# Four result buffers in the expert-slot loop, the last own tile combined in other buffers, and one routing piece split in two

## The chip, the cores and the metric

The kernel runs on one core of a Trainium2 chip. The metric is the device time of one execution in microseconds (us). The kernel before took 1072.61 us, the median of three runs (1068.24 to 1075.55).

TensorE (PE) multiplies and transposes, VectorE (DVE) and ScalarE (ACT) evacuate and combine, GpSimd (POOL) issues the indirect DMAs and SyncE (SP) most of the others. The engines run their own instruction streams in order and wait for each other by semaphores. 16 DMA engines move the data.

## The reference

Two mixture-of-experts layers follow each other on 4 x 1024 tokens of 512 numbers, and the result is added to the input.

```python
# layer 1 ("cond"): 8 experts of 256 columns, 2 chosen per token, plus a shared expert of 512
scores = softmax((x @ wt.T + repeat(g @ wg.T)) / 2)
topk_w, topk_idx = top_k(scores, 2);  topk_w /= topk_w.sum(-1)
y = sum_k topk_w[k] * (leaky(x @ w_gate[e_k]) * (x @ w_up[e_k])) @ w_down[e_k]
y = y + (leaky(x @ sw_gate) * (x @ sw_up)) @ sw_down
# layer 2 ("ffn"): 8 experts, 2 chosen per token
logits = y @ Wg.T
topw, sel = top_k(logits, 2);  topw = softmax(topw)
z = sum_k topw[k] * (y @ We[e_k].T + be[e_k])
out = x + z
```

## The kernel before

Tokens are handled in 32 tiles of 128 rows. Rows that chose an expert are gathered into "slots" of 128 rows that all belong to one expert. Layer 1 has 71 slots over all tokens. Layer 2 is done in two passes, one over each half of the tokens (n = 1 and n = 2), with 39 slots each (`NF`).

Products are taken at higher precision by splitting both operands into a high part (copied by ACT) and a low part (subtracted by DVE), and by adding three products. So a slot of layer 2 costs PE four transposes and 12 matmuls of 512 columns.

**The middle stage.** While the routing of the first half is worked out, the own tiles 16 to 31 are finished one by one. For tile j POOL gathers the two expert rows of each token into `o_z` (`gather_own`), DVE adds them, weighted, to the shared expert's result in PSUM (`combine_own`, result `o_y`), SP stores `o_y` to `y_rows` (`store_own`), and PE transposes `o_y` for the router scores. There is one `o_z` and one `o_y`, so POOL's gather for the last tile (NT - 1 = 31) waits until tile 30 has been combined. In between the weights of layer 2 are loaded in 32 quarters, transposed by PE (`turn_we`), copied by ACT and split by DVE (`we_low`). The last 12 quarters are the loop over `WE_LAST`; before its index 7 DVE combines tile 31. Behind the store of tile 31 SP issues the load of the 2 MB `bias`.

**A pass of layer 2.** In step s PE first transposes slot s + 1 (`turn_ffn`), then multiplies slot s (`multiply`). ACT and DVE make the high and the low part of slot s + 1 (`ffn_hi`, `rows_lo`), in two buffers `rows_T`. DVE adds the bias of the slot's expert to the product in PSUM and writes `res` (`add_bias`). POOL scatters `res` to `z_rows` in DRAM (`scatter_z`, line 942) and gathers a later slot into one of four `slot_rows` (`gather_ffn`, line 845). POOL's written order is gather of slot g + 4, then scatter of slot g. `res` has two buffers, so `add_bias` of slot s waits until the scatter of slot s - 2 has landed. DVE's written order is `rows_lo(s + 1)`, in the first 32 steps of pass 1 perhaps a piece of the routing of the second half, then `add_bias(s)`. The routing has nine pieces (`route(2, part)`), one behind every third step from s = 2 on; part 3 falls in s = 11.

In pass 2 the outputs of the first half are made beside the slots: for each of 16 tiles SP loads the tile of x and its two `z_rows`, DVE combines them (`output`, lines 2057 and 2060), SP stores the result. After the last slot the second half's 16 outputs are made by loads, two DVE operations and a store each, once the last scatters have landed.

DVE's wait for a result buffer, as the kernel before has it:

```python
if not first:
    dve.wait_ge(res_stored[n][b % 2], turns(s - 2, b % 2))
elif n == 2:
    last = NF + s - 2
    dve.wait_ge(res_stored[1][last % 2], turns(last, last % 2))
tt(res[:, pair(n, b), :], ps_o[pair(n, b)], bias[...], ALU.add).then_inc(res_ready[n], 1)
```

Of the kernel before, what the change touches and what calls it, by code (L numbers as in the profile page):

```python
# [25 lines left out]
ALU = mybir.AluOpType  # L26
# [16 lines left out]
def moe_kernel(nc, x, cond, wt, wg, w_gate, w_up, w_down, sw_gate, sw_up, sw_down, Wg, We, be, out):  # L43
# [55 lines left out]
    with ExitStack() as ctx:  # L99
# [326 lines left out]
        res_stored = [sems(f"res_stored{n}_", 2) for n in range(3)]  # L426
# [109 lines left out]
        def pair(n, b):  # L536
            return ring(n, b) % 2

# [25 lines left out]
        def _(sp):  # L564
# [168 lines left out]
            store_own(NT - 1)  # L733
# [35 lines left out]
            for b in range(2):  # L769
                sp.wait_ge(res_stored[1][b], all_turns(NF, b))  # L770
# [14 lines left out]
            for b in range(2):  # L785
                sp.wait_ge(res_stored[2][b], all_turns(NF, b))
# [13 lines left out]
        def _(pool):  # L800
# [118 lines left out]
            run(pool, gather_own, j, NT - 1 - (NT - 1 - j) % 2, 2)  # L919
            for j in range(NT - 1 - (NT - 1 - j) % 2, NT):  # L920
                gather_own(j, j % 2, last=j == NT - 1)
# [16 lines left out]
            def scatter_z(g):  # L938
# [5 lines left out]
                    in_=res[:, pair(n, s % ROWS_RING), :], in_offset=None).then_inc(res_stored[n][s % 2], 16)  # L944
# [13 lines left out]
        def _(pe):  # L958
# [240 lines left out]
            def turn_own(n, j):  # L1199
                pe.wait_ge(o_y_done, j - HALF + 1)  # L1200
                pe.wait_ge(y_copied, n)
                turn(ps_yT, o_y).then_inc(y_turned, 1)
# [90 lines left out]
            for k, q in enumerate(WE_LAST):  # L1293
# [4 lines left out]
                if k == 9:  # L1298
                    pe.wait_ge(o_scored, HALF - 1)
                    turn_own(n + 1, NT - 1)  # L1300
# [315 lines left out]
        def _(dve):  # L1616
# [102 lines left out]
            def route(n, part):  # L1719
                if not 0 <= part < R_PARTS[n]:  # L1720
                    return
# [58 lines left out]
                elif part == 3:  # L1780
# [18 lines left out]
                    after(tt(r.a[:, :, :], r.a[:, :, :], r.end[:, 3, :].unsqueeze(1).to_broadcast(shape), ALU.add))  # L1799
                    for k in range(TOP):  # L1800
# [161 lines left out]

            def we_low(q):
# [48 lines left out]
            for k, q in enumerate(WE_LAST):  # L2012
                if k == 7:
                    combine_own(NT - 1, (NT - 1) % 2, NT - 1)
# [3 lines left out]
            def add_bias(n, s, b, first=False):  # L2018
                e = dve.value_load(expert[n][0:1, bass.ds(s, 1)], min_val=0, max_val=E - 1)
                dve.wait_ge(out_done[n], s + 1)  # L2020
                if not first:
                    dve.wait_ge(res_stored[n][b % 2], turns(s - 2, b % 2))
                elif n == 2:
                    last = NF + s - 2
                    dve.wait_ge(res_stored[1][last % 2], turns(last, last % 2))
                tt(res[:, pair(n, b), :], ps_o[pair(n, b)], bias[:, bass.ds(e, 1), :].rearrange("p a n -> p (a n)"),  # L2026
# [11 lines left out]
            dve.wait_ge(o_stored, 16 * HALF)  # L2038
# [70 lines left out]
```

## Time and profile before

| What | Before |
| --- | --- |
| median of the runs | 1072.61 us |
| lowest and highest of the runs | 1068.24, 1075.55 us |
| the profiled execution | 1074.81 us |
| its span, first to last instruction | 1073.1 us |
| PE busy in the span | 998.7 us (93%) |
| DVE, POOL, ACT busy | 616.8, 329.6, 310.5 us |
| DMA, mean over the span | 210 GB/s |
| mean granted clock of TensorE | 0.974 |

Times in the trace are microseconds from the start of the span. A row of the timeline gives the start, the duration, the engine, the line of the program, the operation, what it writes and reads, how many instructions were merged in it, and in brackets the idle time of the engine before it and what ended that idle time. "issue" stands for a wait that nothing in the profile explains. PEld is TensorE's weight load, which runs beside the matmuls. The granted clock is 1.00 at 2.4 GHz and 0.50 at 1.2 GHz.

### The profile page before, as it was taken

What the parts mean: (1) busy time and instruction counts of PE and PEld (TensorE: products, weight loads), DVE (VectorE), ACT (ScalarE), POOL (GpSimd) and SP (SyncE); (2) the same over time, 40 slices, a digit from 0 to 9 for tenths busy, and PEclk for the clock granted to TensorE, in tenths of its full rate; (3) what the DMA queues carried; (4) which work ended last, traced back from release to release, by engine and by line L of the source; (5) the groups of instructions that cost most, each with busy time, mean ns of one, the idle gap of its engine ahead of it and who ended that gap; (6) DMA issues with size and microseconds to landing.
All of it is one profiled execution on the core that took longest, in us unless ns stands there. A gap on an engine that the chain in (4) does not pass through costs nothing.

```text
span 1073.1 us, 17783 instructions
## 1 busy us (share of the span) xinstructions
PE 998.7 (93%) x4720; PEld 767.7 (72%) x4721; DVE 616.8 (57%) x1017; ACT 310.5 (29%) x588; POOL 329.6 (31%) x378
## 2 busy tenths in 40 slices
PE   7999999799999999999999999999799999998940
PEld 6788888566666666666578888888677887776830
DVE  5767644655555555555465545766565644555637
ACT  4412225333333333333422223333211111111100
POOL 0000023332333333000055421113355565555610
PEclk9999999899999999999999999999999999999975
DMA  9711256889787877533478873544554466888689
GB/s 326 255 48 40 79 196 214 271 267 279 238 256 234 246 243 243 169 117 111 143 244 267 260 230 103 158 133 132 201 167 145 150 196 227 294 305 298 208 315 380
DMA packets 143559, 225.10 MB, mean 210 GB/s; under 512 B 14856, under 2 KB 75784, under 8 KB 143384
## 3 DMA queue, kind: packets, MB, share of 16 engines
q1 hardware_dynamic: 112496, 123.77, 34.4%
q0 software_dynamic: 28944, 97.01, 28.4%
q10 hardware_dynamic: 2072, 3.71, 1.1%
q8 instruction: 27, 0.44, 0.2%
q14 instruction: 20, 0.16, 0.0%
HBM read 145.79 MB, written 78.64 MB: 209 GB/s over the span
## 4 chain that ended last, share of the span: by engine, by line
PE 79%; DMA 11%; DVE 4%; issue 2%; POOL 1%; ACT 1%; DVEq 0%; SPq 0%; ACTq 0%; POOLq 0%
PE ps_gu L1046 34%; PE ps_o L1046 16%; PE ps_o L1143 11%; DMA z_rows<-res,z_index 5%; PE ps_hT L961 2%; DMA last_z<-z_rows 2%; PE ps_o L1094 2%; PE ps_gu L961 2%; PE ps_yT L961 2%; PE ps_xT L961 1%; DMA slot_rows<-y_rows,idx 1%; PE ps_o L993 1%; PE ps_r L1183 1%; PE ps_r L1021 1%; PE ps_yT L1183 1%
## 5 line engine op out<-in xcount | busy, mean ns | idle before, releaser
L1046 PE MATMUL ps_o<-ffn_w,rows_T 128*128 x936 | 239.0, 405 | 7.8 <-DVE rows_T L1841 4.5
L1046 PE MATMUL ps_gu<-gu_w,rows_T 128*128 x852 | 240.5, 431 | 1.8 <-DVE rows_T L1841 1.3
L1046 PEld LDWEIGHTS ps_gu<-gu_w,rows_T 128*128 128x128 f32 x852 | 162.4, 191 | 68.1 <-issue 35.1
L1046 PEld LDWEIGHTS ps_o<-ffn_w,rows_T 128*128 128x128 f32 x936 | 171.7, 190 | 46.5 <-issue 10.8
L845 POOL DMA_INDIRECT gather_ring<-in_x,idx x71 | 72.3, 1018 | 289.2 <-DMA x_slots<-gather_ring 175.8
L1143 PE MATMUL ps_o<-down_w,hid_T 128*128 x284 | 133.8, 594 | 1.1 <-ACT hid_T L1358 0.6
L1841 DVE TENSOR_TENSOR rows_T<-ps_xT,rows_T 128x512 fp32r<-128x512 f32 x126 | 86.7, 688 | 71.1 <-ACT rows_T L1358 71.1
L2026 DVE TENSOR_TENSOR res<-ps_o,bias 128x512 f32<-128x512 f32 x78 | 53.9, 691 | 104.8 <-PE ps_o L1046 57.9
L1358 ACT ACTIVATE rows_T<-ps_xT 128x512 fp32r<-128x512 f32 x126 | 75.8, 602 | 115.3 <-PE ps_xT L961 109.2
L942 POOL DMA_INDIRECT z_rows<-res,z_index x78 | 77.4, 992 | 101.7 <-DVE res L2026 91.7
L1046 PE MATMUL ps_gu<-sh_w,rows_T 128*128 128x512 f32 x384 | 100.2, 408 | 1.2 <-ACT rows_T L1358 0.7
L1046 PE MATMUL ps_gu<-x_T,sh_w 128*128 128x512 f32 x384 | 91.1, 391 | 0.0
L845 POOL DMA_INDIRECT slot_rows<-y_rows,idx x78 | 79.6, 1020 | 30.5 <-issue 21.9
L1046 PEld LDWEIGHTS ps_gu<-x_T,sh_w 128*128 128x128 f32 x384 | 71.6, 188 | 15.0
L1046 PEld LDWEIGHTS ps_gu<-sh_w,rows_T 128*128 128x128 f32 x384 | 70.6, 192 | 16.1 <-ACT rows_T L1358 0.9
L1901 DVE STREAM_TRANSPOSE ps_xT<-rows 128x512 f32<-128x512 f32 x71 | 78.7, 1108 | 5.5 <-DMA rows<-x_slots 1.8
L1907 DVE TENSOR_TENSOR leak<-leak,ps_gu 128x256 f32<-128x256 f32 x71 | 29.9, 421 | 80.4 <-ACT leak L1463 80.4
L1143 PEld LDWEIGHTS ps_o<-down_w,hid_T 128*128 128x128 f32 x284 | 48.5, 191 | 36.1 <-issue 36.1
L866 POOL COPY cols<-pos 128x2 uint32 (+1 forms) x16 | 3.0, 186 | 197.3 <-DMA cond_slots<-res 102.8
L1358 ACT ACTIVATE hid_T<-ps_hT 128x256 f32<-128x256 f32 x71 | 27.3, 384 | 110.7 <-PE ps_o L1143 110.3
L1463 ACT ACTIVATE leak<-ps_gu 128x256 f32<-128x256 f32 x71 | 27.2, 383 | 101.8 <-PE ps_gu L1046 99.4
L1358 ACT ACTIVATE rows_T<-ps_gu 128x512 fp32r<-128x512 f32 x39 | 23.3, 598 | 111.2 <-PE ps_gu L961 111.2
(197 smaller groups left out, 1255.4 us busy)
## 6 DMA issues: line engine op xcount, KB each, us to landing
rows<-x_slots SPq DMA_DIRECT2D x284, 64.0 KB
cond_slots<-res SPq DMA_DIRECT2D x71, 256.0 KB
x_slots<-gather_ring POOLq DMA_DIRECT2D x35, 512.0 KB, 5.5
we_raw<-in_L_ffn_We SPq DMA_DIRECT2D x32, 256.0 KB, 4.1
fin_z<-z_rows SPq DMA_DIRECT2D x16, 512.0 KB, 6.4
last_z<-z_rows SPq DMA_DIRECT2D x16, 512.0 KB, 7.0
x_in<-in_x SPq DMA_DIRECT2D x7, 1024.0 KB, 8.1
gu_raw<-in_L_cond_w_gate SPq DMA_DIRECT2D x8, 512.0 KB, 3.9
```

The lines of the kernel that those rows point to most:

```text
L845: nc.gpsimd.indirect_dma_start(out=dst, out_offset=None, in_=src, in_offset=bass.IndirectOffsetOnAxis(ap=column, axis=0)).then_inc(done, 16)
L942: nc.gpsimd.indirect_dma_start(out=z_rows[n - 1], out_offset=bass.IndirectOffsetOnAxis(ap=z_index[n][:, s:s + 1], axis=0), in_=res[:, pair ...
L961: ins = pe.transpose(dst[:, c * P:(c + 1) * P], src[:, c * P:(c + 1) * P], ident[:, :])
L1046: ins = pe.matmul(dst, lhs(l, c), rhs(r, c), start=n == 0, stop=n == len(steps) - 1)
L1094: ins = pe.matmul(ps_p[t], rows_T[:, u % 2, l, t, :], sh_w[:, 2, r, m, :], start=m + n == 0, stop=m == KC - 1 and n == len(PASSES) - 1)
L1143: ins = pe.matmul(ps_o[b], hid_T[:, 0, c, :], down_w[:, bass.ds(e, 1), c, :].rearrange("p a n -> p (a n)"), start=c == 0, stop=c == MC - 1)
L1358: return nc.scalar.activation(dst, src, ACT.Copy)
L1463: nc.scalar.activation(leak[:, :], ps_gu[b][:, 0:M], ACT.Copy, scale=LEAKY_SLOPE).then_inc(leak_done, 1)
L1841: return tt(buf[:, 1, :, :].rearrange("p c n -> p (c n)"), bank, buf[:, 0, :, :].rearrange("p c n -> p (c n)").bitcast(F32), ALU.subtract)
L1901: nc.vector.transpose(ps_xT.rearrange("p (c g i) -> p c g i", c=KC, g=P // QUARTER), rows[:, b, :].rearrange("p (g j c) -> p c g j", g=P / ...
L1907: tt(leak[:, :], leak[:, :], ps_gu[b][:, 0:M], ALU.max).then_inc(max_done, 1)
L2026: tt(res[:, pair(n, b), :], ps_o[pair(n, b)], bias[:, bass.ds(e, 1), :].rearrange("p a n -> p (a n)"), ALU.add).then_inc(res_ready[n], 1)
```

## The change

Three edits.

1. **Result buffers.** In layer 2 the results go round four buffers: the two of `res` and the two of `rows`, an input buffer of the earlier stages. The scatter of slot number g (counted through both passes) reports to its buffer's own semaphore `z_stored[g % 4]`, and `add_bias` waits for the scatter of slot g - 4. SP's waits for the end of a pass are rewritten for the four semaphores.
2. **Tile 31.** POOL gathers its two rows into `c_p` (free since the 16 tiles of the first half were combined) with no wait for tile 30. DVE combines it into `c_y[:, 0]` before index 3 of the `WE_LAST` loop, not 7. SP stores from there, PE transposes from there.
3. **Routing part 3.** `route` takes a function `mid` and calls it halfway through part 3. In step s = 11 that function does `add_bias(11)` and `rows_lo(13)`, which stood behind the whole part.

```diff
-        res_stored = [sems(f"res_stored{n}_", 2) for n in range(3)]
+        res_stored = [sems("res_stored0_", 2)]
+        z_stored = sems("z_stored", ROWS_RING)
+        z_bank = [res[:, 0, :], res[:, 1, :], rows[:, 0, :], rows[:, 1, :]]
+        def z_count(g, b):
+            return (g - b) * (16 // ROWS_RING) + 16
@@ SP
-            store_own(NT - 1)
+            sp.wait_ge(o_y_done, HALF)
+            sp.dma_start(y_rows[1][(HALF - 1) * P:HALF * P, :], c_y[:, 0, :]).then_inc(o_stored, 16)
-            for b in range(2):
-                sp.wait_ge(res_stored[1][b], all_turns(NF, b))
+            for g in range(NF - ROWS_RING, NF):
+                sp.wait_ge(z_stored[g % ROWS_RING], z_count(g, g % ROWS_RING))
@@ POOL
-            for j in range(NT - 1 - (NT - 1 - j) % 2, NT):
-                gather_own(j, j % 2, last=j == NT - 1)
+            for j in range(pairs_end, NT - 1):
+                gather_own(j, j % 2)
+            pool.wait_ge(o_col_copied, HALF)
+            pool.wait_ge(c_y_done, HALF)
+            for k in range(TOP):
+                gather_by(own_col[:, (NT - 1) % 2, k:k + 1], c_p[:, k, :], cond_out, c_gathered[0])
-                    in_=res[:, pair(n, s % ROWS_RING), :], in_offset=None).then_inc(res_stored[n][s % 2], 16)
+                    in_=z_bank[g % ROWS_RING], in_offset=None).then_inc(z_stored[g % ROWS_RING], 16)
@@ PE
-                    turn_own(n + 1, NT - 1)
+                    turn_own(n + 1, NT - 1, last=True)      # transposes c_y[:, 0, :]
@@ DVE, route part 3
                     after(tt(r.a[:, :, :], r.a[:, :, :], r.end[:, 3, :].unsqueeze(1).to_broadcast(shape), ALU.add))
+                    if mid:
+                        mid()
                     for k in range(TOP):
@@ DVE
+            def combine_last(b):
+                dve.wait_ge(c_gathered[0], TOP * all_turns(HALF, 0) + 32)
+                dve.wait_ge(s_p_done, NT)
+                dve.wait_ge(c_stored[0], all_turns(HALF, 0))
+                stt(out=c_y[:, 0, :], in0=c_p[:, 0, :], scalar=share[0][:, 0, NT - 1:NT],
+                    in1=ps_o[b], op0=ALU.mult, op1=ALU.add).then_inc(o_half, 1)
+                dve.wait_ge(o_half, HALF)
+                stt(out=c_y[:, 0, :], in0=c_p[:, 1, :], scalar=share[0][:, 1, NT - 1:NT],
+                    in1=c_y[:, 0, :], op0=ALU.mult, op1=ALU.add).then_inc(o_y_done, 1)
-                if k == 7:
-                    combine_own(NT - 1, (NT - 1) % 2, NT - 1)
+                if k == 3:
+                    combine_last((NT - 1) % 2)
                 we_low(q)
-                if not first:
-                    dve.wait_ge(res_stored[n][b % 2], turns(s - 2, b % 2))
-                elif n == 2:
-                    last = NF + s - 2
-                    dve.wait_ge(res_stored[1][last % 2], turns(last, last % 2))
-                tt(res[:, pair(n, b), :], ps_o[pair(n, b)], bias[...],
+                place = ring(n, b)
+                if not first:
+                    dve.wait_ge(z_stored[place], z_count((n - 1) * NF + s - ROWS_RING, place))
+                tt(z_bank[place], ps_o[pair(n, b)], bias[...],
                    ALU.add).then_inc(res_ready[n], 1)
+            def next_rows(s):
+                return lambda: (add_bias(1, s, s % ROWS_RING, first=s < ROWS_RING),
+                                rows_lo(1, s + 2, (s + 2) % ROWS_RING))
             for s in range(FFN_REST):
-                rows_lo(1, s + 1, (s + 1) % ROWS_RING)
-                route(2, route_beside(s))
-                add_bias(1, s, s % ROWS_RING, first=s < 2)
+                if lowered < s + 1:
+                    rows_lo(1, s + 1, (s + 1) % ROWS_RING)
+                    lowered = s + 1
+                if route_beside(s) == 3:
+                    route(2, 3, mid=next_rows(s))
+                    lowered = s + 2
+                else:
+                    route(2, route_beside(s))
+                    add_bias(1, s, s % ROWS_RING, first=s < ROWS_RING)
```

## Rows read from the trace of the kernel before

**Rows 1.** Windows: stretch, its length, busy time per engine, clock, DMA share, GB/s.
```profile
776.00:900.00 124.00, 121.68 (x618) 99.93 (x616) 68.89 (x144) 21.97 (x38) 72.70 (x74) 1.00 0.50 164
...
934.00:994.00 60.00, 56.68 (x275) 45.21 (x274) 34.10 (x51) 10.17 (x17) 35.01 (x34) 1.00 0.89 302
...
1038.00:1074.00 36.00, 0.00 (x0) 0.00 (x0) 23.78 (x32) 0.00 (x0) 0.00 (x0) 0.50 0.94 350
```

**Rows 2.** Waits from 900 to 1040: who for whom, total, times, longest.
```profile
DVE res L2026 <- DMA z_rows<-res,z_index: 36.2, 16, 4.3
...
PEld ps_xT L961 <- DMA slot_rows<-y_rows,idx: 5.9, 4, 2.1
```

**Rows 3.** Timeline of the end of the middle stage and of the first slots.
```profile
744.80 0.94 POOL L845 DMA_INDIRECT o_z<-cond_slots,cols  x1 [4.49 <-DVE o_y L1960]
...
749.41 0.69 DVE L1966 TENSOR_TENSOR ffn_w<-ps_hT,ffn_w 128x512 fp32r<-128x512 f32 x1 [0.46 <-ACT ffn_w L1358]
...
752.93 0.75 DVE L1960 SCALAR_TENSOR_TENSOR o_y<-o_z,share,o_y 128x512 f32<-128x512 f32 x1
...
759.15 3.07 PE L1046 MATMUL ps_o<-ffn_w,rows_T 128*128 x12 [0.42 <-issue]
...
764.00 0.69 DVE L1841 TENSOR_TENSOR rows_T<-ps_gu,rows_T 128x512 fp32r<-128x512 f32 x1 [5.40 <-DMA bias<-in_L_ffn_be]
...
764.93 4.61 PE L1046 MATMUL ps_o<-ffn_w,rows_T 128*128 x12 [2.28 <-DVE rows_T L1841]
...
769.74 3.04 PE L1046 MATMUL ps_o<-ffn_w,rows_T 128*128 x12
```

**Rows 4.** The chain that ended last: start, duration, what.
```profile
754.09 9.88 DMA bias<-in_L_ffn_be
```

**Rows 5.** Windows of 2 us around the load of the bias.
```profile
752.00:754.00 2.00, 0.29 (x3) 0.25 (x3) 1.97 (x4) 0.71 (x2) 0.00 (x0) 1.00 1.04 357
...
766.00:768.00 2.00, 2.00 (x6) 1.61 (x5) 0.32 (x1) 0.00 (x0) 1.69 (x2) 0.50 0.23 86
```

**Rows 6.** Timeline around routing part 3 in pass 1.
```profile
802.96 3.04 PE L1046 MATMUL ps_o<-ffn_w,rows_T 128*128 x12
...
803.33 0.29 DVE L1799 TENSOR_TENSOR r_a<-r_a,r_end 128x128 f32<-128x128 f32 x1
...
806.58 0.69 DVE L2026 TENSOR_TENSOR res<-ps_o,bias 128x512 f32<-128x512 f32 x1 [0.84 <-PE ps_o L1046]
...
808.11 3.07 PE L1046 MATMUL ps_o<-ffn_w,rows_T 128*128 x12 [1.67 <-DVE rows_T L1841]
```

**Rows 7.** Timeline of pass 2: multiplies, two gathers, one transpose that waits.
```profile
896.16 3.04 PE L1046 MATMUL ps_o<-ffn_w,rows_T 128*128 x12
...
899.40 3.04 PE L1046 MATMUL ps_o<-ffn_w,rows_T 128*128 x12
...
901.61 0.97 POOL L845 DMA_INDIRECT slot_rows<-y_rows,idx  x1 [0.30 <-issue]
...
913.93 3.05 PE L1046 MATMUL ps_o<-ffn_w,rows_T 128*128 x12
...
917.92 0.97 POOL L845 DMA_INDIRECT slot_rows<-y_rows,idx  x1 [0.30 <-issue]
...
925.38 0.42 PEld L961 LDWEIGHTS ps_xT<-ident,slot_rows 128*128 128x128 f32 x4 [2.12 <-DMA slot_rows<-y_rows,idx]
...
1025.82 5.88 PE L1046 MATMUL ps_o<-ffn_w,rows_T 128*128 x24 [0.23 <-issue]
```

**Rows 8.** The tile slot_rows from 900 to 1035: its gathers' time to landing.
```profile
DMA to landing us min/median/max: 3.1/5.2/7.9
```

**Rows 9.** Page, queues: packets, MB, share of 16 engines.
```profile
q0 software_dynamic: 28944, 97.01, 28.4%
```

**Rows 10.** Timeline of the end of pass 2.
```profile
1034.14 0.69 DVE L2026 TENSOR_TENSOR res<-ps_o,bias 128x512 f32<-128x512 f32 x1 [2.35 <-DMA z_rows<-res,z_index]
...
1037.85 4.11 SPq L790 DMA_DIRECT2D last_z<-z_rows  x5
```

More of the change, by code:

```diff
@@ L784, in _ @@
                              ).then_inc(f_x_loaded[k % FD], 16)
-            for b in range(2):
-                sp.wait_ge(res_stored[2][b], all_turns(NF, b))
+            for g in range(2 * NF - ROWS_RING, 2 * NF):
+                sp.wait_ge(z_stored[g % ROWS_RING], z_count(g, g % ROWS_RING))
             for k in range(HALF):
@@ L918, in _ @@
             j = HALF + Y_STEPS - OWN_LAG
-            run(pool, gather_own, j, NT - 1 - (NT - 1 - j) % 2, 2)
-            for j in range(NT - 1 - (NT - 1 - j) % 2, NT):
-                gather_own(j, j % 2, last=j == NT - 1)
+            pairs_end = NT - 1 - (NT - 1 - j) % 2
+            run(pool, gather_own, j, pairs_end, 2)
+            for j in range(pairs_end, NT - 1):
[4 more added lines that the diff above has]
+                gather_by(own_col[:, (NT - 1) % 2, k:k + 1], c_p[:, k, :], cond_out, c_gathered[0])
             pool.wait_ge(routed[1], 1)
@@ L1197, in turn_y, with turn_own @@
                 turn(ps_yT, c_y[:, b, :]).then_inc(y_turned, 1)
-            def turn_own(n, j):
+            def turn_own(n, j, last=False):
                 pe.wait_ge(o_y_done, j - HALF + 1)
                 pe.wait_ge(y_copied, n)
-                turn(ps_yT, o_y).then_inc(y_turned, 1)
+                turn(ps_yT, c_y[:, 0, :] if last else o_y).then_inc(y_turned, 1)
             def turn_we(q):
@@ L1717, in hots, with route @@
                    value.unsqueeze(2).to_broadcast(chunk_hi), ALU.mult).then_inc(r_hot_made[n], 1)
-            def route(n, part):
+            def route(n, part, mid=None):
                 if not 0 <= part < R_PARTS[n]:
+                    if mid:
+                        mid()
                     return
@@ L1799, in route @@
                     after(tt(r.a[:, :, :], r.a[:, :, :], r.end[:, 3, :].unsqueeze(1).to_broadcast(shape), ALU.add))
+                    if mid:
+                        mid()
                     for k in range(TOP):
@@ L2070, in _ @@
             for s in range(F_FROM):
-                ffn_step(2, s, s, first=True)
+                ffn_step(2, s, s)
             for f in range(FD):
```

3 lines of the change are left out of this document (2 added, 1 removed).

## The prediction

> **What bounds the kernel now.** I read the page first, then the windows by stretch [rows 1]. TensorE is busy for 93% of the span, so the question is where it stands still beside the three edits. Pass 1 of layer 2 runs with half of the DMA capacity taken, the inner part of pass 2 with 0.89, and the end (from 1038) with 0.94 and no TensorE work at all: there the DMA engines set the time, and nothing in this change touches that stretch. Next came the waits of pass 2 [rows 2]: VectorE stood 36.2 us for scatters to land before it could reuse a result buffer. That is the time the first edit goes for, but it is VectorE's idle time, not TensorE's. So I listed TensorE's multiplies alone.
>
> An undisturbed slot takes 3.24 us (899.40 less 896.16) [rows 7]. Pass 2 has 39 slots: 38 x 3.235 + 3.05 = 126.0 us. It took from 896.16 to 1025.82 + 5.88 = 1031.70, which is 135.5 [rows 7]. **TensorE loses 9.6 us in pass 2**, against 36.2 us of waiting on VectorE: most of that wait is hidden by the slots that TensorE still has. In pass 1 the timeline shows two losses near the edits, at the second slot [rows 3] and behind routing part 3 [rows 6].
>
> **Edit 2, tile 31.** POOL's gather for tile 31 waited 4.49 us for tile 30's combine and began at 744.80 [rows 3]; without that wait it begins at 740.3. Its second half follows some 1.3 us later, and with the 5.2 us that a slot gather takes [rows 8] it is there by about 747. VectorE then combines before index 3, whose `we_low` ran at 749.41 behind 0.46 us of idle time [rows 3], so at about 748.95, and is done after two operations of 0.75 us at 750.5 instead of 753.68 (752.93 + 0.75) [rows 3]. The work is the same, only earlier; three `we_low`s with their copies and transposes slip by about 1 us and make it up in the gaps behind, so I give the weights 0.3 us of gain (bounds 0 and 0.6). SP's store and the load of the bias move up with the combine, from 754.09 to about 751.
>
> That load took 9.88 us [rows 4], and it is what VectorE waited 5.40 us for before it could lower the second slot's rows; TensorE's second multiply began at 764.93, not at 759.15 + 3.24 = 762.39 [rows 3]. That is 2.55 us. With the load at 751 and the same duration the bias lands at 760.9, and the rows (0.69 us and some 0.25 to TensorE) are ready at about 761.8: the wait is gone. The bounds: 0 if the load does not land sooner, because the DMA engines were full at 752 to 754, before the load began (share 1.04) [rows 5]; 2.55 if it does. I take 2.55, as the two gathers of tile 31 (0.5 MB) and the next slot gathers leave that crowd earlier too.
>
> Behind the stall the clock fell: at 766 to 768 it was 0.50 (1.2 GHz) [rows 5], and the second multiply and the transposes after it took 769.74 - 764.93 = 4.81 us instead of 3.24 [rows 3]. TensorE had waited 2.28 us just before. Without that wait I expect no fall: 1.57 us (bounds 0 and 1.57). In 752 to 754 TensorE was busy for only 0.29 of 2 us and the clock stayed at 1.00 [rows 5], so not every gap brings the fall; that it is spared here is likely, not certain. **Edit 2 together: 0.3 + 2.55 + 1.57 = 4.4 us.**
>
> **Edit 3, part 3.** Multiply 12 began at 802.96, so the next was due at 806.20; it began at 808.11, as `rows_lo(13)` stood behind the whole part [rows 6]. Loss 1.9 us. In the new order the part breaks off after line 1799 (803.62), `add_bias(11)` follows after 0.84 us (it must read its expert number first, as the row at 806.58 shows) and `rows_lo(13)` ends near 805.8: in time. The second half of the part is late next: from 803.62 to 806.58 - 0.84 = 805.74 it took 2.1 us, so it now ends at 807.9; after 0.84 us come `add_bias(12)` and `rows_lo(14)`, ready for TensorE at about 810.1, while multiply 14 is due at 809.44. So 0.65 us stay. **Gain 1.3 us** (bounds 0.5, one such bubble more, and 1.9).
>
> **Edit 1, the buffers.** It adds no instruction on any engine; it only changes which scatter `add_bias` waits for. A scatter now has four slots, 12.9 us, to land, less about 2 us from the multiply's end to POOL's issue. VectorE's 36.2 us should fall to nearly nothing. What TensorE gains is less, because four of its transposes waited for a slot gather, 5.9 us in all [rows 2], and only part of that delay is a late issue. When undisturbed, POOL issues the gather of slot g + 4 2.21 us after multiply g begins (901.61 less 899.40) [rows 7]. The transpose that needs it is due 0.33 us before multiply g + 3, so the gather has 3 x 3.235 - 2.21 - 0.33 = 7.2 us. The gathers of this stretch land in 5.2 us (median), 7.9 at most [rows 8]. The one that cost most was issued 3.99 us after its multiply (917.92 less 913.93), 1.8 us late since POOL stood in `scatter_z` behind VectorE's wait, and TensorE's weight load waited 2.12 us for it [rows 7]: 0.3 us of that remains. Of the other three, gone through in the same way, one was late only by its issue, and two were issued in time and simply took over 7.2 us; those keep about 0.7 and 1.2 us. So 2.2 of the 5.9 us stay, and the other 9.6 - 5.9 = 3.7 us, which stand behind VectorE's wait, go: 7.4 us regained. The same bytes in less time bring the DMA share from 0.89 to about 0.89 x 60/56.7 = 0.94 [rows 1], so I take off 1.4 us, as much as two more gathers late by 0.7 us. **Gain 6 us** (bounds: 0, and 9.6).
>
> The Trainium skill (Perfetto Trace Analysis, Optimization Strategy) says that one gap repeating on the engine that ought to be saturated can mean too few buffers for the next tile. By that rule alone all 9.6 us would go, and the sum would be 3.6 us lower; the rows say that part of the gap ends with a gather, which has its four buffers already. Whole, it is the second rival.
>
> **The end of pass 2.** The last `add_bias` waited 2.35 us for a scatter [rows 10]; with four buffers it can start when TensorE ends, at 1031.7 instead of 1034.14: 2.4 us. The loads of the last outputs began at 1037.85 when the last scatter had landed [rows 10]. The DMA engines are still loading `last_x` then, so the last scatter may land more slowly: I take **2 us** (bounds 0 and 2.4).
>
> **Sum.** 4.4 + 1.3 + 6 + 2 = 13.7 us off the profiled execution's 1074.81: 1061.1. The median of the runs, 1072.61, lies 2.2 lower, which would make 1058.9. I say 1060.
>
> **Rivals.**
> - *The bias lands no sooner.* The engines were full before its load began [rows 5], and it would only queue longer. Then 2.55 and 1.57 us are lost from the sum: 13.7 - 4.1 = 9.6, time about 1065. Against it: two gathers of 0.25 MB leave the crowd 4.5 us earlier.
> - *All gaps of pass 2 go.* 9.6 for 6, 1.9 for 1.3, 2.4 for 2: 18.3 us, time about 1056. For it speaks that in 934 to 994 TensorE was busy for 56.7 of 60 us at a DMA share of 0.89 [rows 1], so the full pace is not far off; against it speak the gathers of over 7.2 us [rows 8].
> - *The gathers take over.* The buffers remove VectorE's wait, but scatters are let go sooner, stand in front of the gathers, and pass 2 keeps its 9.6 us: gain 7.7, time about 1067. It needs a typical gather of about 7.2 + 3 x 9.6/32 = 8.1 us in the 32 slots beside outputs (a gather has three slots of time, so a slot grows by a third of its delay), more than the longest of now [rows 8]. The Trainium skill (DMA: Bandwidth & Descriptors, SWDGE vs HWDGE vs iDMA) says that DMAs issued by GpSimd have one queue, with which each engine takes turns with the hardware queues; the page's single q0 with 97 MB [rows 9] agrees, so a gather can stand behind a scatter.
> - *Slower than before.* The same mechanism further on: to lose the other 7.7 us as well and 10.7 more, pass 2 would have to lose 28 us, 0.88 a slot, so the typical gather 7.2 + 3 x 0.88 = 9.8 us. From 8.8 us on (17.3 us lost in pass 2) the change costs time. The longest of now took 7.9 us [rows 8].
> - *Neither buffers nor bias do anything:* the first and the third together, gain 3.6 us, time about 1071.
>
> **How the numbers follow.** Chances: forecast 0.42, bias no sooner 0.15, all gaps go 0.15, gathers take over 0.15, neither 0.06, slower 0.07. A measurement of this kernel can tell about 1% (10.7 us) from no change. Faster by over 1% are the case of all gaps, most of the forecast case and a few of the others: 0.58. Within 1%: 0.36, slower 0.06. The range 1053 to 1069 leaves out the two worst cases and the best corner (all gaps, on a fast run).
>
> **What would show it.** In the changed profile: the bias landing by 761 and the second multiply at 762.4 with the clock at 1.00; multiply 13 on time and multiply 14 about 0.6 us late; VectorE's waits for `z_rows` in pass 2 near zero, TensorE's loss there 3 to 4 us, all of it ending with `slot_rows` gathers; the loads of the last outputs some 4 us behind TensorE's end, not 1037.85 - 1031.70 = 6.15 us. The forecast is wrong if gathers of pass 2 take over 7.2 us at the median, or if the bias load grows by the 3 us it was moved.

## The result, and the profile after

| What | Before | After |
| --- | --- | --- |
| median of 13 runs each | 1070.34 us | 1062.63 us |
| lowest and highest | 1068.24, 1075.55 us | 1059.36, 1069.04 us |
| the profiled execution, its span | 1074.81, 1073.1 us | 1061.34, 1059.5 us |
| mean granted clock in it | 0.974 | 0.978 |

The three runs of the kernel before that the prediction knew (median 1072.61) are among its 13. The ratio after to before is 0.992, 95% interval 0.991 to 0.994: 0.8% or 7.7 us faster by the medians. The two profiled executions lie 13.5 us apart, almost twice as much, and why that is so turned out to be half of the lesson. Beside the kernel before on another occasion (experiment 9) the changed kernel took 1061.20 us against 1070.70, ratio 0.991 (0.989 to 0.994).

**Tile 31.** The timeline of the changed kernel at the end of the middle stage and at the first slots, as [rows 3] and [rows 5] had it for the kernel before:

```profile
740.80 0.95 POOL L853 DMA_INDIRECT c_p<-cond_slots,cols  x1 [0.30 <-issue]
...
747.23 0.75 DVE L1989 SCALAR_TENSOR_TENSOR c_y<-c_p,share,c_y 128x512 f32<-128x512 f32 x1
...
755.71 3.07 PE L1060 MATMUL ps_o<-ffn_w,rows_T 128*128 x12 [0.26 <-issue]
...
758.53 0.69 DVE L1859 TENSOR_TENSOR rows_T<-ps_gu,rows_T 128x512 fp32r<-128x512 f32 x1 [3.21 <-DMA bias<-in_L_ffn_be]
...
759.47 3.07 PE L1060 MATMUL ps_o<-ffn_w,rows_T 128*128 x12 [0.25 <-DVE rows_T L1859]
...
762.74 3.04 PE L1060 MATMUL ps_o<-ffn_w,rows_T 128*128 x12
```

And the load of the bias in the chain that ended last, against [rows 4]:

```profile
748.39 10.12 DMA bias<-in_L_ffn_be
```

POOL's gathers follow each other with no wait, VectorE's combine is done at 747.98 instead of 753.68, and the bias load starts 5.7 us sooner. But the first multiply starts sooner as well, by 3.44 us (755.71 for 759.15), so VectorE still waits 3.21 us for the bias. The second multiply comes 3.76 us behind the first; 3.24 would be the full pace. The third follows 3.27 us later: the clock did not fall here.

**Part 3.** The timeline of the changed kernel around the split piece, against [rows 6]:

```profile
796.34 0.29 DVE L1815 TENSOR_TENSOR r_a<-r_a,r_end 128x128 f32<-128x128 f32 x1
797.49 0.69 DVE L2053 TENSOR_TENSOR rows<-ps_o,bias 128x512 f32<-128x512 f32 x1 [0.85 <-DVE r_a L1815]
...
799.20 3.04 PE L1060 MATMUL ps_o<-ffn_w,rows_T 128*128 x12
...
803.11 3.08 PE L1060 MATMUL ps_o<-ffn_w,rows_T 128*128 x12 [0.43 <-issue]
```

The bias is added to slot 11 in the middle of the part. Multiply 13 (799.20) is on time; multiply 14 comes 803.11 - 799.20 = 3.91 us behind it, 0.67 late. Before, multiply 13 was 1.9 us late and 14 on time.

**Pass 2.** The waits of the changed kernel from 890 to 1030 (who for whom, total, times, longest), against [rows 2]:

```profile
DVE res L2053 <- PE ps_o L1060: 22.1, 12, 2.4
DVE rows L2053 <- PE ps_o L1060: 20.5, 12, 2.5
...
PEld ps_xT L975 <- DMA slot_rows<-y_rows,idx: 1.4, 2, 1.2
```

VectorE's 36.2 us of waiting for scatters are gone without a rest: it now waits for TensorE. TensorE's waits for slot gathers fell from 5.9 to 1.4 us. The windows, against [rows 1] (stretch, length, busy time of PE, PEld, DVE, ACT, POOL, clock, DMA share, GB/s):

```profile
925.00:985.00 60.00, 58.95 (x289) 47.73 (x288) 37.42 (x54) 10.80 (x18) 35.63 (x36) 1.00 0.92 312
1023.00:1059.00 36.00, 0.00 (x0) 0.00 (x0) 23.78 (x32) 0.00 (x0) 0.00 (x0) 0.50 0.96 350
```

In 60 us of the inner part TensorE is busy for 58.95 us instead of 56.68, and the DMA share rose from 0.89 to 0.92. The ends of pass 2, against [rows 7] and [rows 10]:

```profile
887.91 3.04 PE L1060 MATMUL ps_o<-ffn_w,rows_T 128*128 x12
...
1013.05 5.88 PE L1060 MATMUL ps_o<-ffn_w,rows_T 128*128 x24 [0.46 <-DVE rows L2053]
...
1023.15 4.86 SPq L798 DMA_DIRECT2D last_z<-z_rows  x5
```

Pass 2 takes 1013.05 + 5.88 - 887.91 = 131.0 us, 4.5 less than before. The last loads begin 4.2 us behind TensorE's end instead of 6.15. From there the DMA engines set the time, as before, and need 36.35 us (1059.5 - 1023.15) instead of 35.25 (1073.1 - 1037.85): 1.1 of the 1.9 us is given back.

### The profile page after: what moved, and what is told of

Same layout as the page of the kernel before. It is cut to its first block, busy times and chain, and to the rows that moved or that the text cites. A ratio compares the mean times of both kernels' runs of the same rounds, so it can differ in the third digit from the quotient of the medians.

```text
span 1059.5 us, 17782 instructions
## 1 busy us (share of the span) xinstructions
PE 993.9 (94%) x4720; PEld 765.1 (72%) x4721; DVE 618.6 (58%) x1017; ACT 311.1 (29%) x588; POOL 327.2 (31%) x378
## 4 chain that ended last, share of the span: by engine, by line
PE 87%; DMA 6%; DVE 3%; issue 2%; ACT 1%; POOL 1%; ACTq 0%; SPq 0%; DVEq 0%; POOLq 0%
PE ps_gu L1060 34%; PE ps_o L1060 22%; PE ps_o L1157 11%; PE ps_hT L975 2%; DMA last_z<-z_rows 2%; PE ps_gu L975 2%; PE ps_o L1108 2%; PE ps_xT L975 2%; PE ps_yT L975 2%; PE ps_o L1007 1%; PE ps_r L1197 1%; PE ps_r L1035 1%; PE ps_yT L1108 1%; PE ps_hT L1108 1%; DMA bias<-in_L_ffn_be 1%
## 5 line engine op out<-in xcount | busy, mean ns | idle before, releaser
L1157 PE MATMUL ps_o<-down_w,hid_T 128*128 x284 | 133.9, 594 | 1.1 <-ACT hid_T L1372 0.6
L2053 DVE TENSOR_TENSOR res<-ps_o,bias 128x512 f32<-128x512 f32 x40 | 27.6, 691 | 46.4 <-PE ps_o L1060 40.8
L956 POOL DMA_INDIRECT z_rows<-res,z_index x40 | 39.5, 988 | 46.9 <-DVE res L2053 45.3
```

The source lines that it names most:

```text
L956: nc.gpsimd.indirect_dma_start(out=z_rows[n - 1], out_offset=bass.IndirectOffsetOnAxis(ap=z_index[n][:, s:s + 1], axis=0), in_=z_bank[g % ...
L1157: ins = pe.matmul(ps_o[b], hid_T[:, 0, c, :], down_w[:, bass.ds(e, 1), c, :].rearrange("p a n -> p (a n)"), start=c == 0, stop=c == MC - 1)
L2053: tt(z_bank[place], ps_o[pair(n, b)], bias[:, bass.ds(e, 1), :].rearrange("p a n -> p (a n)"), ALU.add).then_inc(res_ready[n], 1)
```

## The experiments

To compare profiles I use one mark: the start of the last routing product on `r_hot` in the middle stage (737.88 before, 736.83 after), which none of the edits touches and which moves by several us from execution to execution all the same. A table of all profiles stands behind the experiments.

### 1. Tile 31 alone

```diff
-            run(pool, gather_own, j, NT - 1 - (NT - 1 - j) % 2, 2)
...
+            for k in range(TOP):
+                gather_by(own_col[:, (NT - 1) % 2, k:k + 1], c_p[:, k, :], cond_out, c_gathered[0])
...
-                if k == 7:
-                    combine_own(NT - 1, (NT - 1) % 2, NT - 1)
+                if k == 3:
+                    combine_last((NT - 1) % 2)
```

> The kernel before with edit 2 alone (tile 31 in other buffers, combined before index 3). Theory: the bias lands some 6 us sooner against the first slot's multiply, the second multiply of pass 1 starts 3.3 to 3.8 us after the first instead of 5.78, and the third follows after 3.24 us at full clock instead of 4.81. With about 0.8 us that the weights' loop gains, 3 to 4.5 us less than before (ratio 0.996 to 0.997). Rival: the load only queues longer: 5 us or more from the first to the second multiply, no difference in time. Second rival: the fall of the clock does not hang on this wait but comes at a random place of the stage: then the third multiply is at full clock in some profiles of the old order too, and the gain is about 2 us.

Measured: 1065.91 us, ratio 0.994 (0.992 to 0.996). The bias load was issued at 748.90 and took 11.3 us; VectorE waited 4.43 us for it and the second multiply came 5.07 us behind the first. So a stall of 1.8 us stayed although the load started sooner. No fall of the clock followed.

### 2. Part 3 alone

```diff
+                    if mid:
+                        mid()
...
+                if route_beside(s) == 3:
+                    route(2, 3, mid=next_rows(s))
+                    lowered = s + 2
```

> The kernel before with edit 3 alone (routing part 3 split). Theory: multiply 13 of pass 1 comes 3.24 us after multiply 12 (before 5.15), multiply 14 comes 3.9 us after 13: 1.24 us less, ratio 0.999, too little for the timing of whole runs to show. Rival: the split only moves the bubble: multiply 14 some 5 us after 13, no gain. The profile has the old order of tile 31, so it also shows once more whether the second multiply waits for the bias (5.8 us) and whether the clock falls behind it (4.8 us).

Measured: 1068.74 us, ratio 0.997 (0.995 to 0.999), which is 3.3 us by the medians; the stretch that the edit touches is 1.2 us shorter in the profile (125.23 for 126.42), as expected. Multiply 13 was on time and 14 came 3.91 us behind it, the same 0.67 late as in the full change. The clock was at 0.50 from 753 to 763 here, ahead of the first multiply and during it.

### 3. Four buffers alone

```diff
+        z_bank = [res[:, 0, :], res[:, 1, :], rows[:, 0, :], rows[:, 1, :]]
...
+                    dve.wait_ge(z_stored[place], z_count((n - 1) * NF + s - ROWS_RING, place))
+                tt(z_bank[place], ps_o[pair(n, b)], bias[...],
```

> The kernel before with edit 1 alone (four result buffers). Theory: pass 2 takes 130 to 132 us from its first multiply to its end (before 135.5, 126.0 without any stall), VectorE's waits for z_rows there are near zero, and the last loads start 4 us behind TensorE's end instead of 6.15: 4 to 6 us less, ratio 0.995. Rival: the gathers take over: pass 2 at 135 us with waits of TensorE for slot_rows of 8 us or more; no gain.

Measured: 1067.13 us, ratio 0.996 (0.994 to 0.998). No wait of VectorE for a scatter was left; pass 2 took 130.5 us, as in the full change.

### 4. The changed kernel with the gathers issued one slot earlier

POOL issues the gather of slot g + 5 ahead of the scatter of slot g, instead of the gather of g + 4.

```diff
-            for g in range(ROWS_RING):
+            for g in range(ROWS_RING + 1):
                 gather_ffn(g)
             for g in range(2 * NF):
-                if g + ROWS_RING == NF:
+                ahead = g + ROWS_RING + 1
+                if ahead == NF:
...
-                if g + ROWS_RING < 2 * NF:
-                    gather_ffn(g + ROWS_RING)
+                if ahead < 2 * NF:
+                    gather_ffn(ahead)
                 scatter_z(g)
```

> The changed kernel, with POOL's order shifted by one: the gather of slot g + 5 stands in front of the scatter of slot g, so each gather is issued some 2.5 us earlier and has about 9.7 us instead of 7.2 to land. Theory (what is left in pass 2 is gathers that take over 7.2 us): pass 2 at 126 to 128 us instead of 131.0, 3 to 5 us less than the changed kernel, ratio to the kernel before 0.988 to 0.990. Rival (what is left is VectorE's order of add_bias, output and rows_lo, or code fetches): pass 2 stays at 130 us or more, and the time is that of the changed kernel (0.992).

Measured: 1057.74 us, ratio to the kernel before 0.989 (0.986 to 0.991). Pass 2 took 125.5 us, with no multiply late. The window of 60 us:

```profile
926.00:986.00 60.00, 60.00 (x300) 49.18 (x298) 39.16 (x57) 10.78 (x18) 39.53 (x38) 1.00 0.95 323
```

TensorE is never idle, at a DMA share of 0.95. So everything that pass 2 still lost in the changed kernel hung on when a gather was issued, and the DMA engines do carry the full pace. By the medians it beats the changed kernel too (1057.74 for 1062.63 us), though it did not run beside it, and the intervals of the two ratios (0.986 to 0.991, and 0.991 to 0.994) just touch.

### 5. The earlier gathers with two buffers

The edit of experiment 4, made to the kernel before.

```diff
+                ahead = g + ROWS_RING + 1
...
-                if g + ROWS_RING < 2 * NF:
-                    gather_ffn(g + ROWS_RING)
+                if ahead < 2 * NF:
+                    gather_ffn(ahead)
```

> The kernel before, with two result buffers, tile 31 and part 3 as they were, and only POOL's order shifted by one (the gather of slot g + 5 in front of the scatter of slot g). Theory: gathers then come in time, but VectorE still waits some 30 us for scatters, and rows_lo and the next add_bias stand behind that wait, so pass 2 keeps about half of its 9.6 us: 129 to 131 us; the last loads start 6 us behind TensorE's end as before. Ratio 0.995. Rival (the gathers' issue was the only thing that reached TensorE, and four result buffers were one way to hasten it): pass 2 at 126 to 127 us with two buffers too, ratio 0.992.

Measured: 1069.69 us, ratio 1.000 (0.997 to 1.002). The waits of this kernel from 885 to 1035:

```profile
DVE res L2027 <- DMA z_rows<-res,z_index: 46.2, 22, 5.6
```

VectorE's wait for the scatters grew from 36.2 to 46.2 us while TensorE's waits for gathers vanished; pass 2 took 134.5 us. The scatters took 5.6 us to land at the median, as before, so the stall only went from the one wait to the other. That is neither of the two outcomes that I had expected (129 to 131 us, or 126 to 127). The earlier gathers are worth nothing without the four buffers and 5.5 us with them.

### 6. The wait for the bias one step later

In the kernel before, the rows of the second slot are lowered ahead of VectorE's wait for the bias.

```diff
             rows_lo(1, 0, 0)
+            rows_lo(1, 1, 1)
             dve.wait_ge(bias_loaded, 16)
...
+                if s:
+                    rows_lo(1, s + 1, (s + 1) % ROWS_RING)
```

> The kernel before with one statement moved: VectorE lowers the second slot's rows before it waits for the bias, not behind. Theory: the bias is needed by add_bias alone, which comes a slot later, so the second multiply starts 3.3 us after the first at full clock (4.8 where the clock is low) and the stall of 2.55 us is gone with the bias as late as ever; the fall of the clock in the middle stage stays, as it follows the gap in TensorE's work before tile 31's transpose. 1 to 2.5 us less than before, ratio 0.998 to 0.999. Rival: the third multiply waits instead, for add_bias of the first slot: its distance is 5 us or more, and nothing is gained.

Measured: 1071.37 us, ratio 1.001 (0.998 to 1.003). The first multiplies in its timeline:

```profile
764.97 3.07 PE L1046 MATMUL ps_o<-ffn_w,rows_T 128*128 x12 [0.41 <-issue]
...
768.23 3.05 PE L1046 MATMUL ps_o<-ffn_w,rows_T 128*128 x12
...
771.47 0.71 PE L1046 MATMUL ps_o<-ffn_w,rows_T 128*128 x2
```

The stall is gone whole, and no later multiply waits in its place (distances 3.26 and 3.24 us; this execution came to the mark at 743.71, so its times stand some 6 us later). Yet the time is that of the kernel before; the interval allows a gain of 1.8 us at most. So the 2.55 us in front of the second multiply that my sum counted is more than the kernel before loses there in its usual execution.

### 7. All gaps that I knew of

Experiment 4, with the wait moved as in 6, part 1 of the routing interrupted as well, and part 3 interrupted for two slots.

```diff
+            rows_lo(1, 1, 1)
...
-                if route_beside(s) == 3:
-                    route(2, 3, mid=next_rows(s))
...
+                if part in (1, 3):
+                    pair_of = (s,) if part == 1 else (s, s + 1)
+                    route(2, part, mid=next_rows(*pair_of))
```

> The changed kernel with the earlier gathers, the moved wait for the bias, and the routing's parts 1 and 3 each interrupted for the slots' work (part 3 for two slots). Theory: pass 1 loses only the routing's matmuls (four times 0.85 us) and some 0.5 us, pass 2 nothing: first multiply of pass 1 to the end of pass 2 255 to 257 us (changed kernel 263.2, kernel before 272.6); 1.5 us less than with early gathers alone, ratio 0.986 to 0.988. Rival: the parts' gaps only move to later slots: distances of 3.9 us or more at slots 7 to 9 or 14 to 17, and the time is that of early gathers alone (0.9885).

Measured: 1058.15 us, ratio 0.989 (0.987 to 0.991), the same as experiment 4. Pass 1 from the third multiply on was 1.4 us shorter than in 4 (123.9 for 125.3), since multiplies 7 and 14 were on time; from TensorE's end to the end of the span it took 1.0 us longer (41.8 for 40.75), and pass 2 0.25. In these two profiles the transfers at the end took back most of what pass 1 had gained.

### 8. The kernel before with less to load in pass 2

```diff
+                cut = D if first else D // 8
-                sp.dma_start(fin_x[:, b, :], xf[bass.ds(f * P, P), :]).then_inc(f_x_loaded[b], 16)
+                sp.dma_start(fin_x[:, b, 0:cut], xf[bass.ds(f * P, P), 0:cut]).then_inc(f_x_loaded[b], 16)
```

and the same cut in the load of `fin_z`.

> The kernel before, where in pass 2 the loads of x and z rows for the outputs 4 to 15 of the first half bring only 64 of 512 columns (the rest of these tiles is computed from what the buffers held). It leaves out some 8 MB of DMA traffic. Theory: scatters and gathers take long in pass 2 because these loads share the DMA engines; without them scatters land in 3 to 4 us as in pass 1, VectorE waits for z_rows under 8 us in all, and pass 2 takes 127 to 129 us with two buffers. Rival: the latency is the indirect DMA's own queue: landings stay at 5 to 6 us in the median, VectorE still waits over 25 us.

Measured: 1065.50 us in a single run; the argument rests on its stages. In the window of 60 us, and in the waits from 885 to 1035:

```profile
934.00:994.00 60.00, 60.00 (x299) 49.21 (x298) 38.37 (x57) 11.41 (x19) 36.36 (x37) 1.00 0.71 216
```
```profile
DVE res L2028 <- DMA z_rows<-res,z_index: 13.7, 5, 3.6
```

With two buffers, and no other edit, TensorE is never idle in the inner part, and pass 2 takes 127.1 us. The DMA share is 0.71. Scatters land in 3.4 us at the median instead of 5.6, slot gathers in 3.8 instead of 5.1. VectorE's waits for scatters fell to 13.7 us, where I had expected under 8. The two buffers were short only because the transfers were crowded.

### 9 and 10. The changed kernel once more, and without the edit of tile 31

The first is unaltered. The second has edits 1 and 3 alone:

```diff
-                if k == 3:
-                    combine_last((NT - 1) % 2)
+                if k == 7:
+                    combine_own(NT - 1, (NT - 1) % 2, NT - 1)
```

with the gathers, the store and the transpose of tile 31 as they were before.

> The changed kernel once more, unaltered, beside the kernel without the edit of tile 31 and on the same chip. The three parts alone gained 6.1, 3.3 and 4.9 us in the medians, 14.3 together, but all three together only 7.7. Theory 'noise and luck': the parts add up to what the profiles show from the last routing product on (6.5 + 1.2 + 7.2 = 14.9 for the parts, 12.5 for the whole), and the 7.7 was low: this run gains 9 to 12 us, ratio 0.988 to 0.992. Theory 'the parts overlap': what one part gains another would have gained too, or the end gives it back: the ratio is again 0.992 to 0.994. Third multiply of the FFN stage 26 to 27.5 us behind the last product of the routing, pass 2 131 us.

> Four result buffers and the split routing piece, without the edit of tile 31. If the parts add up, it lies 4 to 6 us behind the changed kernel of this call (ratio about 0.995 to the kernel before); if the edit of tile 31 gains only because it shifts when the clock falls, 2 us or less. In its profile the third multiply should come 30 to 32 us behind the last product of the routing, as in the three profiles with the old order (27.8 to 31.9), and pass 2 should take 130.5 to 131 us.

Measured: 1061.20 us, ratio 0.991 (0.989 to 0.994), and 1064.87 us, ratio 0.994 (0.992 to 0.996). By the medians the edit of tile 31 is thus worth 3.7 us on top of the two others, though the two intervals overlap. The three edits alone gained 6.1, 3.3 and 4.9 us (experiments 1 to 3), 14.3 in sum, against 7.7 and 9.5 for the whole. The lower ends of their three intervals add up to 7.9 us, so the times of whole runs don't tell whether the parts add up. In experiment 10 the third multiply came 28.6 us behind the mark, not the 30 to 32 that I had expected.

The windows of the kernel without the edit, then of the changed kernel in experiment 9, with the rows of TensorE in front of tile 31's transpose:

```profile
752.00:756.00 4.00, 1.80 (x12) 1.39 (x12) 3.32 (x6) 1.79 (x3) 0.95 (x1) 0.94 1.05 355
756.00:760.00 4.00, 4.00 (x26) 4.00 (x25) 1.96 (x3) 2.02 (x5) 0.00 (x0) 0.64 1.04 385
```
```profile
755.48 1.07 PE L968 MATMUL ps_yT<-ident,o_y 128*128 128x128 f32 x4 [2.20 <-issue]
```
```profile
752.00:756.00 4.00, 4.00 (x35) 3.56 (x35) 3.47 (x6) 3.50 (x7) 0.00 (x0) 1.00 1.08 398
756.00:760.00 4.00, 2.71 (x16) 2.02 (x14) 1.43 (x3) 1.68 (x3) 1.89 (x2) 1.00 0.94 392
```
```profile
751.38 0.63 PE L1228 MATMUL ps_hT<-ident,we_raw 128*128 128x128 f32 x4 [1.41 <-DVE ffn_w L1995]
...
753.04 0.60 PE L975 MATMUL ps_yT<-ident,c_y 128*128 128x128 f32 x4
```

In the old order TensorE stands still for 2.20 us in front of tile 31's transpose (1.80 of 4 us busy), and then the clock is down, a mean of 0.64 in the next 4 us. In the new order TensorE runs into that transpose (753.04) without a gap, is busy through these 4 us, and the clock stays at 1.00. It stands still there too, but for 1.41 us and a little earlier, in front of a transpose of the weights. The stall for the bias is not smaller in the new order: the second multiply was 1.0 us late in experiment 9 and on time in 10.

### 11. The changed kernel with less to load in pass 2

The edit of experiment 8, made to the changed kernel.

```diff
+                cut = D if first else D // 8
```

> The changed kernel with the loads of the outputs 4 to 15 cut to 64 of 512 columns (it leaves out the other columns, about 8 MB of traffic, so its outputs there are not those of the reference). Theory 'crowded transfers': the late gathers of pass 2 are late because they share the DMA engines with those loads; without them gathers land in 4 us or less, pass 2 takes 125.5 to 126.5 us, as with the earlier gathers, and the two-buffer kernel's 127.1 is nearly reached without buffers at all. Rival 'order on the queue': gathers stay late since they stand behind a scatter on their own queue, whatever else moves: pass 2 stays at 129 us or more.

Measured: 1063.02 us in a single run. Slot gathers land in 3.7 us at the median; pass 2 takes 128.1 us, which lies between my two expectations: two late multiplies are left (4.89 and 4.12 us behind the ones before them), near the first outputs, whose loads are not cut, and near the last loads. All late ones between them are gone. So crowding makes the gathers late, and the four buffers bring nothing where there is none: 128.1 with four, 127.1 with two.

### 12. The kernel before once more

Unaltered.

> The kernel before once more, for a second profile of it: it tells which of its idle times stand in each execution and which come and go with the clock. Expected to stay: about 1.5 us in front of the second multiply (VectorE waiting for the bias), 1.9 us at multiply 13, VectorE's waits for z_rows of 30 to 40 us in pass 2, pass 2 at 134 to 136 us. Expected to move: the clock's falls to 0.50 between 740 and 770 us, the time of the last product of the routing (737 to 744 us in the profiles of the kernels with this order).

Measured: 1068.88 us, 5.9 less than the first profiled execution. Its first multiplies:

```profile
758.95 3.07 PE L1046 MATMUL ps_o<-ffn_w,rows_T 128*128 x12 [0.39 <-issue]
...
762.45 3.06 PE L1046 MATMUL ps_o<-ffn_w,rows_T 128*128 x12
...
765.70 3.05 PE L1046 MATMUL ps_o<-ffn_w,rows_T 128*128 x12
```

Here the second multiply is 0.26 us late instead of 2.54, where I had expected 1.5 again, and no fall of the clock follows. From the mark to the third multiply this execution takes 3.85 us less than the one that my sum was read from. What stayed: multiply 13 (5.12 us behind 12), VectorE's 32.0 us of waiting for scatters, pass 2 with 133.9 us.

### All profiles by stage

In us: from the mark to the third multiply of layer 2; from there to the first multiply of pass 2; pass 2 to TensorE's end; from there to the end of the span. Each is a difference of two starts, or of a start and an end, in the timeline. "Late fall" tells whether the granted clock went below 0.9 in some 2-us window between 752 and 770.

| Profile | mark to third | rest of pass 1 | pass 2 | after it | late fall |
| --- | --- | --- | --- | --- | --- |
| before | 31.86 | 126.42 | 135.54 | 41.40 | yes |
| before, experiment 12 | 28.01 | 126.65 | 133.88 | 40.87 | no |
| 6, bias wait later | 27.76 | 126.36 | 134.42 | 41.25 | no |
| 5, early gathers, two buffers | 30.95 | 127.02 | 134.45 | 40.75 | yes |
| 8, before, less to load | 28.97 | 126.47 | 127.08 | 41.94 | no |
| 2, part 3 alone | 30.95 | 125.23 | 136.45 | 41.42 | yes |
| 3, buffers alone | 31.24 | 126.55 | 130.53 | 39.73 | yes |
| 10, without tile 31 | 28.58 | 125.18 | 130.75 | 39.55 | yes |
| 1, tile 31 alone | 27.42 | 126.40 | 133.40 | 41.53 | no |
| after | 25.91 | 125.17 | 131.02 | 40.57 | no |
| after, experiment 9 | 27.74 | 125.26 | 131.33 | 40.27 | no |
| 11, after, less to load | 25.79 | 125.18 | 128.10 | 39.80 | no |
| 4, early gathers | 26.90 | 125.31 | 125.48 | 40.75 | no |
| 7, all gaps | 26.76 | 123.90 | 125.73 | 41.77 | no |

## Why the prediction was right or wrong

1060 us was said and 1062.6 measured, inside the range. But "faster by over 1%" was given 0.58 and "within 1%" 0.36, and 0.8% came. That the total is near is luck: two errors offset each other. The sum, 13.7 us, is 4 us more than the stages show below, and 6.0 more than the medians. And it was taken off the profiled 1074.81 us and the first median, 1072.61, with 1060 between the two results; the median of all 13 runs is 1070.34, so the start was 2.3 to 4.5 us too high. The profiled execution of after, 13.5 us below it, seemed to confirm the sum; of those 13.5, 1.05 came ahead of the mark, and 3.85 more, in the stretch up to the third multiply, are not lost in the other profile of the kernel before (experiment 12).

Term by term, with the means of the profiles in the table (experiments 6 to 8 and 11 only where their own edits leave the stage alone):

| Term | forecast | measured | from |
| --- | --- | --- | --- |
| edit 2, tile 31 | 4.4 | 3.3 | 30.08 (seven old, without 6) less 26.75 (1, after, 9, 11, 4) |
| edit 3, part 3 | 1.3 | 1.3 | 126.5 (before, 12, 3, 1) less 125.2 (2, 10, after, 9) |
| edit 1, pass 2 | 6 | 3.8 | 134.7 (before, 12, 6, 2, 1) less 130.9 (3, 10, after, 9) |
| end of pass 2 | 2 | 1.3 | 41.3 less 40.0 (the same) |
| sum | 13.7 | 9.7 | against 7.7 and 9.5 us by the medians |

**Edit 2: the size was near, the working was not.** Of the 3.3 us, 2.5 come ahead of the first multiply (0.3 forecast), 0.6 at the second (2.55) and 0.2 at the third (1.57), by the same profiles.

The step "three `we_low`s slip and make it up, so I give the weights 0.3 us" failed: the mark to the first multiply is 2.5 us shorter (22.1 to 19.6). About 1.0 of it is order alone: the second profile of before and that of experiment 9, which both have one clock fall between 740 and 746 and none later, have 21.26 and 20.27 us. TensorE's gaps in front of tile 31's transpose, 0.52 and 1.71 us in the former, become the one of 1.41 in the latter. The rest goes with the clock, as far as these profiles tell.

The step "the wait for the bias is gone", 2.55 us, failed too. VectorE still waits 2.4 to 4.4 us for the bias in experiments 1, 4 and 9 and in the changed kernel. Counted from the mark, the load is issued 3.7 us earlier (12.3 for 16.0, means of six and eight profiles), but it takes 10.2 us instead of 8.1, and the first multiply moves up by 2.5. So the bias lands 2.8 us behind the start of the first multiply, where it landed 2.2 behind it in the old order. Seen from there it lands no sooner, and it queues longer: that was the first rival. The profiled pair alone, with 9.9 and 10.1 us for the load and the bias 4.8 and 2.8 us behind the first multiply's start, would have told otherwise.

And "behind the stall the clock fell" did not hold as a cause: in experiment 1 the second multiply is 1.8 us late, and no fall follows. The late fall is seen in five of the eight profiles in which tile 31 is combined late, and in none of the six in which it is combined early. In four of the five it comes at or behind the gap in front of tile 31's transpose, ahead of the first multiply or under it; only in the first profile, the one that I read, does it come under the second, behind the stall. That TensorE, kept busy by the earlier transpose, keeps its clock is what these rows suggest. It isn't shown for certain: the gap is 2.20 to 2.63 us in experiments 2, 5 and 10 and 1.7 in the other five, of which only 3 has the fall there, while 6, 8 and 12 have none.

**Edit 3** held step by step: multiply 13 on time, 14 late by 0.6 to 0.7 us for the 0.65 forecast, in each kernel with the edit but 7, which interrupts the part twice.

**Edit 1: the mechanism was right, the gathers' budget was not.** That the buffers end VectorE's 36.2 us and that TensorE keeps losing to gathers came as forecast, and the rival in which gathers take over did not: the median gather went from 5.1 to 5.5 us (895 to 1025), far from 8.1. The failed step is "the gather has 7.2 us" and, with it, "3 to 4 us, all of it ending with `slot_rows` gathers". The loss was 5.0 us, and the waits in the profile show only about 2 of it. The rows of one late multiply in the changed kernel, with the multiply beside which its gather was issued, POOL's scatter ahead of that gather, the gather and TensorE; then the gather's time to landing from the view of the tile:

```profile
929.50 3.04 PE L1060 MATMUL ps_o<-ffn_w,rows_T 128*128 x12
...
930.90 0.99 POOL L956 DMA_INDIRECT z_rows<-rows,z_index  x1 [1.34 <-DVE rows L2053]
...
932.20 0.97 POOL L853 DMA_INDIRECT slot_rows<-y_rows,idx  x1 [0.30 <-issue]
...
938.86 0.60 PE L975 MATMUL ps_gu<-ident,slot_rows 128*128 128x128 f32 x4
...
940.10 2.14 PE L1060 MATMUL ps_o<-ffn_w,rows_T 128*128 x8 [0.64 <-issue]
```
```profile
DMA to landing us min/median/max: 6.5/6.5/6.5
```

The gather landed at 932.20 + 6.5 = 938.7, and the transposes ran at 938.86, on time. Still the multiply behind them began at 940.10 instead of 939.21: 0.89 us late, with 0.64 us of idle time that the profile puts down to no wait. The gather itself was issued 2.70 us behind its multiply (932.20 - 929.50) and not 2.21, so it had 6.7 us and not 7.2: POOL's scatter ahead of it had waited for VectorE until 930.90. Experiment 4 takes the gather out from behind that scatter. And one that did wait:

```profile
901.40 0.42 PEld L975 LDWEIGHTS ps_xT<-ident,slot_rows 128*128 128x128 f32 x4 [1.18 <-DMA slot_rows<-y_rows,idx]
...
902.55 3.07 PE L1060 MATMUL ps_o<-ffn_w,rows_T 128*128 x12 [0.49 <-issue]
```

The wait is 1.18 us, the multiply 1.7 us late (4.94 us behind the one before it). So in these two cases a gather that lands just in time, or late, costs 0.9 and 0.5 us on top of the wait that is shown. My reading is that TensorE then has not got the multiply behind the transposes ready in time; it is inferred from the "issue" time and not shown. That the gathers are the cause is shown: with their issue moved up by a slot, and nothing else, all of these gaps go (experiment 4). So the rival "all gaps of pass 2 go" was one edit away.

The Trainium skill (Perfetto Trace Analysis, Optimization Strategy) says that the same gap repeating on the engine that should be saturated can mean too few buffers. The trace agrees by half: two buffers more removed 3.8 of some 9 us, and experiment 8 shows the gap gone with two buffers and lighter traffic. The Trainium skill (DMA: Bandwidth & Descriptors, Anatomy of one DMA — SWDGE (gpsimd) path) fits a transfer by 2.0 us and the bytes over 436 GB/s, which makes 2.6 us for a gather of 256 KB as an estimate. Here the median was 3.7 to 3.8 us in light traffic (experiments 8 and 11) and 5.1 to 5.5 in heavy, and the measurement decides.

**The end.** The last loads begin 1.9 us closer to TensorE's end, for 2.0 forecast. But the stretch behind them, bound by the DMA engines, grew by 1.1 us in the profiled pair; over the profiles 1.3 us remain.

**The range and chances.** The forecast's own spread came from the mechanisms alone. It left out that the executions of one kernel differ by 7 to 10 us (1068.24 to 1075.55 before, 1059.36 to 1069.04 after).

## What to carry to other kernels

Take a second profile before you put a price on a stall: a wait or a clock fall seen in one execution may be that execution's own, and a sum must be set against the median, not against the profile it was read from. When a wait for a buffer is removed, ask at once which transfer is late next and issue that one earlier too: here four buffers alone brought 3.8 us in pass 2, earlier gathers alone nothing, both together some 9. And when a chain is moved up, move the consumer in your sum as well: the first multiply came earlier with the bias load, and the stall between them stayed.

## What had not been expected of the hardware

- The granted clock falls to 0.50 for 3 to 10 us at differing places between 740 and 770 from one execution to the next. A fall between 740 and 752 appears in eight of the fourteen profiles, in either order. In the changed kernel's runs the time goes with the mean granted clock: 1059.36 us at 0.980, 1067.53 and 1069.04 at 0.975 and 0.974.
- The mark, which lies ahead of all edits, was reached between 736.76 and 743.71 us in the fourteen profiles.
- With the DMA share at 0.95 over 60 us, TensorE was never idle (experiment 4), while at 0.89 it lost 3.3 us in as long (56.68 busy, [rows 1]). The share alone didn't tell how much room there was; the time of issue did. The slot gathers of experiment 4 even took longer to land, 6.0 us at the median for 5.5 in the changed kernel (895 to 1025), and no multiply of pass 2 was late.
